# One-sample pair products issued in parts between the matmuls of a pick and of a dense layer

## The edit

The two `("gram", ...)` steps of each tile leave the lists. `gram_unit` becomes `gram_part`, which issues 32 samples instead of 64; a tile has four parts. The four parts of a block's second tile are issued inside the next block's first pick, after its 2nd, 6th, 10th and 14th matmul; those of a first tile inside the first dense layer over the pairs, after its 2nd, 5th, 8th and 11th matmul (in the first block, inside the step `("next", 0)`). The products of the last tile stay in one row. Some gather signals move to other matmuls.

```diff
--- before.py
+++ after.py
@@ -34,6 +34,9 @@
 QB = TB * Q
 UQ = 16
 UNITS = Q // UQ
+PARTS = 4
+PQ = Q // PARTS
+IN_PICK, IN_DENSE = range(1, 16, 4), range(1, 12, 3)
 NB2 = 2 * NB
 FP = 32
 K = (NF - 1) // 2
@@ -83,13 +86,13 @@
 
 
 
-STEPS = [("rows", 0, 0), ("staged", 0), ("gram", 1, 0), ("gram", 1, 1), ("staged", 1), ("pick", 0), ("rows", 0, 1),
+STEPS = [("rows", 0, 0), ("staged", 0), ("staged", 1), ("pick", 0), ("rows", 0, 1),
          ("pick", 1), ("rows", 0, 2), ("pick", 2), ("rows", 0, 3), ("pick", 3), ("rows", 0, 4), ("pick", 4),
-         ("dense", 0), ("gram", 0, 0), ("rows", 1, 0), ("gram", 0, 1), ("dense", 1), ("rows", 1, 1),
+         ("dense", 0), ("rows", 1, 0), ("dense", 1), ("rows", 1, 1),
          ("rows", 1, 2), ("dense", 2), ("rows", 1, 3), ("rows", 1, 4), ("dense", 3)]
 
 FIRST_STEPS = [("rows", 0, 0), ("own", 0), ("own", 1), ("rows", 0, 1), ("own", 2), ("rows", 0, 2), ("own", 3),
-               ("rows", 0, 3), ("own", 4), ("rows", 0, 4), ("gram", 0, 0), ("next", 0), ("gram", 0, 1), ("next", 1),
+               ("rows", 0, 3), ("own", 4), ("rows", 0, 4), ("next", 0), ("next", 1),
                ("rows", 1, 0), ("next", 2), ("rows", 1, 1), ("rows", 1, 2), ("rows", 1, 3), ("rows", 1, 4)]
 
 HIGH_AT = {None: (0, 1), ("rows", 0, 0): (2, 3), ("own", 0): (4, 5), ("own", 1): (6,), ("rows", 0, 1): (7,),
@@ -137,10 +140,10 @@
 MLP = 7
 STORES = 2 * 16
 
-SIGNALS = {("rows", 0, 0): (0,), ("pick", 0): (0, 5, 10), ("rows", 0, 1): (0,), ("pick", 1): (2, 7, 12),
+SIGNALS = {("rows", 0, 0): (0,), ("pick", 0): (0, 4, 8, 12), ("rows", 0, 1): (0,), ("pick", 1): (2, 7, 12),
            ("rows", 0, 2): (1,), ("pick", 2): (2, 7, 12), ("rows", 0, 3): (0,), ("pick", 3): (2, 7, 12),
-           ("pick", 4): (0, 5, 10, 14), ("dense", 0): (1, 3), ("rows", 1, 0): (0,), ("dense", 1): (0, 3, 6),
-           ("rows", 1, 1): (0,), ("dense", 2): (0, 2, 5), ("rows", 1, 3): (0,), ("dense", 3): (0,)}
+           ("pick", 4): (2, 7, 12), ("dense", 0): (1, 3), ("rows", 1, 0): (0,), ("dense", 1): (0, 2, 4, 6),
+           ("rows", 1, 1): (0,), ("dense", 2): (0, 4), ("rows", 1, 3): (0,), ("dense", 3): (0,)}
 FIRST_SIGNALS = {**{(kind, p): tuple(n for a in range(len(tables_of[p])) for n in (16 * a + 3, 16 * a + 11))
                     for kind, tables_of in (("own", OWN), ("next", NEXT)) for p in range(len(tables_of))},
                  **{("rows", 1, k): (0,) for k in range(len(ROWS[1]))}}
@@ -431,13 +434,15 @@
                     last = signal(b, step, a, pe.transpose(turn_ps[:, slot(b, step), a, :], rows[t][:, j, :], ident))
                 last.then_inc(group_done, 1)
 
-            def pick(b, step, x, bank, moving, a=0):
+            def pick(b, step, x, bank, moving, a=0, pairs_of=None):
 
                 for c in range(VC):
                     for m in range(SPLIT):
                         last = signal(b, step, (VC * a + c) * SPLIT + m,
                                       pe.matmul(bank, parts[:, x, m, c, :], moving[:, c, :],
                                                 start=(c == 0 and m == 0), stop=(c == VC - 1 and m == SPLIT - 1)))
+                        if pairs_of and c * SPLIT + m in IN_PICK:
+                            gram_part(*pairs_of, IN_PICK.index(c * SPLIT + m))
                 return last
 
             def pick_narrow(kind, p):
@@ -449,7 +454,8 @@
                 for a, x in enumerate(tables_of[p]):
                     pe.wait_ge(part_lo, x + 1)
                     last = pick(0, step, x, turn_ps[:, slot(0, step), 2 * a:2 * a + 2, :],
-                                onehot[(first + p) % HOT][:, :, a * NB:(a + 1) * NB], a)
+                                onehot[(first + p) % HOT][:, :, a * NB:(a + 1) * NB], a,
+                                pairs_of=(0, 0) if step == ("next", 0) and a == 0 else None)
                 last.then_inc(group_done, 1)
 
             def pick_rows(b, odd, g, n):
@@ -458,21 +464,25 @@
                 x = g if odd else SIDE + g
                 group_slot(b, step)
                 pe.wait_ge(onehot_done, PRE + SIDE * b + g + 1)
-                pick(b, step, x, turn_ps[:, slot(b, step), 0:n // P, :], hot(odd, g)[:, :, 0:n]).then_inc(group_done, 1)
-
-            def gram_unit(b, t, u):
+                pick(b, step, x, turn_ps[:, slot(b, step), 0:n // P, :], hot(odd, g)[:, :, 0:n],
+                     pairs_of=(b - 1, 1) if b and g == 0 else None).then_inc(group_done, 1)
+
+            def gram_part(b, t, part):
 
                 T = TB * b + t
-                if u == 0:
+                if part == 0:
                     pe.wait_ge(group_out, feat_end(b, t))
                     pe.wait_ge(staged_out, TB * b + t + 1)
-                wait(pe, unit_out, UNITS * T + u - 1)
-                for r in range(UQ):
+                u, r0 = part * PQ // UQ, part * PQ % UQ
+                if r0 == 0:
+                    wait(pe, unit_out, UNITS * T + u - 1)
+                for r in range(r0, r0 + PQ):
                     for s in range(S):
                         one = feat[t][:, u * UQ + r, s, :]
                         last = pe.matmul(gram_ps[s * FP:s * FP + NF, u % 2, r * NF:(r + 1) * NF], one, one,
                                          start=(r == 0), stop=True, skip_group_check=True)
-                last.then_inc(unit_done, 1)
+                if r0 + PQ == UQ:
+                    last.then_inc(unit_done, 1)
 
             def dense(run, layer, t=None):
 
@@ -507,6 +517,8 @@
                                 last.then_inc(mlp_done, 1)
                             elif t is None:
                                 signal(None, ("dense", 1), 4 * c + j, last)
+                            if t is None and 4 * c + j in IN_DENSE:
+                                gram_part(run + 1, 0, IN_DENSE.index(4 * c + j))
                 elif layer == 2:
                     for j in range(2):
                         for c in range(4):
@@ -536,7 +548,7 @@
                     elif kind == "rows":
                         turn_rows(b, *step)
                     elif kind == "gram":
-                        gram_unit(b - step[0], *step)
+                        gram_part(b - step[0], *step)
                     elif kind == "dense":
                         dense(b - 1 if len(step) == 1 else b, *step)
 
@@ -548,8 +560,8 @@
                 block_steps(2 * i - 1, 1, STEPS)
                 block_steps(2 * i, 0, STEPS)
             block_steps(BLOCKS - 1, 1, LAST_STEPS, NB)
-            for u in range(UNITS):
-                gram_unit(BLOCKS - 1, 1, u)
+            for part in range(PARTS):
+                gram_part(BLOCKS - 1, 1, part)
             for layer in (1, 2, 3):
                 dense(BLOCKS - 1, layer, 0)
             for layer in range(4):
```

## What the kernel has to compute

```python
e = stack([tbl_f[ids[:, f]] for f in range(26)], axis=1)       # 2048 x 26 x 128, tables of 1000 to 125000 rows
all_emb = concatenate([bottom[:, None, :], e], axis=1)         # 2048 x 27 x 128
gram = einsum('bfd,bgd->bfg', all_emb, all_emb)                # one 27 x 27 product for each sample
z = gram[:, triu_i, triu_j]                                    # 351 pairs for each sample
h = concatenate([z, bottom], axis=1)                           # 2048 x 479
h = maximum(h @ W_top1 + b_top1, 0)                            # 479 -> 512
h = maximum(h @ W_top2 + b_top2, 0)                            # 512 -> 256
y = h @ W_top3                                                 # 256 -> 1
```

## Baseline

| | before |
|---|---|
| median of 3 runs | 500.43 us (500.21 to 504.66) |
| profiled execution, its own time | 504.0 us |
| span of its trace | 502.1 us |
| granted TensorE clock, mean | 0.861 of full speed |
| TensorE matmul busy | 375.3 us (75%), 5636 instructions |
| VectorE busy | 207.0 us (41%) |
| ScalarE busy | 166.9 us (33%) |
| GpSimd busy | 248.6 us (50%) |
| chain of waits: PE / issue / DVE | 56% / 18% / 13% |

### Its profile

The page is one execution under the profiler, slowest core; times in us unless marked ns, Lnnn a source line. Parts: engine busy times, 40 slices in busy tenths (PEclk is TensorE's granted clock), DMA queues, the critical chain, the costliest instruction groups (busy, mean ns, idle before and its releaser), DMA issues.

```text
span 502.1 us, 12500 instructions
## 1 busy us (share of the span) xinstructions
PE 375.3 (75%) x5636; PEld 310.9 (62%) x5636; DVE 207.0 (41%) x88; ACT 166.9 (33%) x297; POOL 248.6 (50%) x264
## 2 busy tenths in 40 slices
PE   0877851885979768886959949795869949766966
PEld 0866751764867556664847737674747738765864
DVE  4988560280717225280615507190625503230000
ACT  2454042230353116331343315431353314431512
POOL 5574375365445646366446646466346646461010
PEclk9987885697779969799888959899888979877989
DMA  8998121434125412434115411434115411431110
GB/s 187 245 260 232 36 52 48 152 75 131 29 58 172 144 30 59 142 77 138 27 41 178 147 38 45 154 76 137 29 45 175 151 36 41 147 93 59 27 59 10
DMA packets 34108, 49.97 MB, mean 100 GB/s; under 512 B 21253, under 2 KB 23730, under 8 KB 33161
## 3 DMA queue, kind: packets, MB, share of 16 engines
q1 hardware_dynamic: 25214, 32.27, 21.8%
q0 software_dynamic: 8320, 16.86, 13.2%
q10 hardware_dynamic: 522, 0.07, 0.1%
HBM read 38.67 MB, written 10.49 MB: 98 GB/s over the span
## 4 chain that ended last, share of the span: by engine, by line
PE 56%; issue 18%; DVE 13%; another core or an unknown queue 5%; ACT 3%; DMA 3%; ACTq 1%; SPq 0%; DVEq 0%
PE turn_ps L439 19%; PE gram_ps L473 13%; DVE onehot L697 12%; PE mlp_ps L503 9%; PE turn_ps L431 6%; PE mlp_ps L516 6%; PE mlp_ps L487 2%; PE mlp_ps L524 1%; DVE parts L736 1%; ACT feat L576 1%; DMA work<-tbl 1%; DMA ids<-idx_own 1%; ACT feat L609 1%; ACTq L285 0%
## 5 line engine op out<-in xcount | busy, mean ns | idle before, releaser
L402 POOL DMA_INDIRECT rows<-tbl,idx x256 | 245.8, 960 | 208.3 <-PE turn_ps L439 81.0
L439 PE MATMUL turn_ps<-onehot,parts 125*128 125x512 f32 (+1 forms) x800 | 178.0, 382 | 17.5 <-DVE parts L736 7.5
L697 DVE TENSOR_TENSOR onehot<-ids,rows_at 125x4096 fp32r<-125x4096 int32 (+1 forms) x39 | 160.3, 4143 | 47.6 <-PE turn_ps L439 30.1
L439 PEld LDWEIGHTS turn_ps<-onehot,parts 125*128 125x128 f32 x800 | 142.5, 214 | 44.3 <-issue 13.1
L473 PE MATMUL gram_ps<-feat 128*27 128x27 f32 x4096 | 67.0, 215 | 86.8 <-issue 77.5
L473 PEld LDWEIGHTS gram_ps<-feat 128*27 128x27 f32 x4096 | 56.2, 128 | 101.6 <-issue 88.7
L730 DVE COPY gram<-gram_ps 128x432 f32<-128x432 f32 x32 | 19.4, 608 | 219.5 <-PE gram_ps L473 219.5
L576 ACT ACTIVATE feat<-turn_ps 128x512 f32<-128x512 f32 (+2 forms) x80 | 76.4, 988 | 78.8 <-PE turn_ps L431 57.1
L609 ACT ACTIVATE feat<-turn_ps 128x128 f32<-128x128 f32 x70 | 22.7, 433 | 112.0 <-remote 45.5
L431 PE MATMUL turn_ps<-const,rows 128*128 128x128 f32 x272 | 45.5, 295 | 17.0 <-DMA rows<-tbl,idx 13.7
L431 PEld LDWEIGHTS turn_ps<-const,rows 128*128 128x128 f32 x272 | 34.3, 150 | 25.3 <-issue 20.5
(11 more groups left out here) (22 smaller groups left out, 83.6 us busy)
## 6 DMA issues: line engine op xcount, KB each, us to landing
ids<-idx_cols SPq DMA_DIRECT2D x7, 1024.0 KB
scratch<-gram SPq DMA_DIRECT2D x7, 864.0 KB
rows<-tbl,idx POOLq DMA_INDIRECT x256
work<-tbl SPq DMA_DIRECT2D x7, 448.0 KB
scratch<-gram SPq DMA_DIRECT2D x7, 416.0 KB
pairs<-scratch SPq DMA_DIRECT2D x84, 29.2 KB
ids<-idx_cols SPq DMA_DIRECT2D x7, 256.0 KB
third<-tbl SPq DMA_DIRECT2D x3, 448.0 KB
```

Of the source, the lines that this page charges most:

```text
L402: pool.indirect_dma_start(rows[t][:, j, :], None, tables[TABLE_AT[j - 1]], bass.IndirectOffsetOnAxis(ap=idx[t][:, j - 1:j], axis=0)).then_ ...
L439: pe.matmul(bank, parts[:, x, m, c, :], moving[:, c, :], start=(c == 0 and m == 0), stop=(c == VC - 1 and m == SPLIT - 1)))
L697: dve.tensor_tensor(onehot_of, ids_of.rearrange("p (o n) -> p o n", o=1).to_broadcast((VP, VC, n)), rows_at[0:VP, :].rearrange("p (c o) -> ...
```

## Expected

The prediction took TensorE to bound the kernel, with some 75 us of gaps ahead of the pair products on the chain; removing two thirds, 50 us, with nothing for the clock, gave 451 us, range 424 to 483.

## Timing with the edit

Slower: a run takes 6.3% more time than it did.

| | before | after |
|---|---|---|
| median, ten runs of each | 501.65 us (498.61 to 504.66) | 534.37 us (530.19 to 537.65) |
| ratio to before | | 1.0635 (95% interval 1.0584 to 1.0685) |
| span of the trace | 502.1 us | 529.4 us |
| TensorE matmul busy | 375.3 us (75%) | 410.5 us (78%) |
| granted TensorE clock, mean | 0.861 | 0.852 |

The account below looks back on a forecast made before the run.

Parts of the forecast that it names:

- TensorE bounds the kernel here and its idle time sits in the products: Pair products on TensorE: 4,096 matmuls busy for 67.0 us, preceded by 86.8 us idle, all gaps on the chain setting the end.
- All 77.5 us of "issue" ahead of the products is one thing, instructions that arrive too slowly for such short matmuls: Idle time ahead of pair products: read, without proof, as slow instruction supply; matmuls could take about 3 us a tile, not 8.5.
- the single matmuls 0.7 us apart: One tile's products on TensorE: after 30 quick matmuls, single ones come with gaps, then 192 run in 2.20 us.
- The long matmuls between the parts let the supply catch up, two thirds of the gaps go, 50 us: Between runs of 32 samples: supply catches up during long matmuls, saving 50 us of some 75; some gaps stay.
- Nothing for the clock: The forecast time counts no gain or loss from TensorE's clock.
- Risk: the late indices make the last one-hot of a block late, 520 us: Late indices queue behind a later store: gaps stay, each block's last one-hot comes some 3 us late, giving about 520 us.

## Review

### Why the prediction was wrong

**The main cause.** The change lost because GpSimd's row gathers starve the short pair products, in gaps of about 0.7 us, and the change spreads the products over longer stretches. More gathers fall into these, and the long matmuls in them then run at a lower clock. With the gathers left out the old kernel took 404.8 us and the changed one 384.3: the change alone is worth 20 us. With them the two took 501.7 and 534.4 us. So the gathers cost the old kernel 97 us and the changed one 150, and these 53 us more eat the 20 and leave the 33 us of loss. The time over which a tile's products are in progress rose from 139 to 228 us in all, the number of gathers that fall into it from 54 to 95, and the gaps of 0.55 to 0.8 us ahead of the products from 73 to 128, so that there is more than one for a gather; with the gathers left out 5 and 2 of them remain.

**Where the 53 us lie.** TensorE's busy time and the idle time ahead of it, us, with gathers less without:

| group | before | after | more |
|---|---|---|---|
| pair products | 153.8 - 75.9 = 77.9 | 156.2 - 55.2 = 101.0 | 23.1 |
| pair layer | 40.4 - 39.8 = 0.6 | 61.1 - 44.9 = 16.2 | 15.6 |
| 512-column picks | 132.8 - 126.8 = 6.0 | 147.1 - 127.5 = 19.6 | 13.6 |

Together that is 52 us. In the first row 12 us are idle time and 11 us busy time, single matmuls between gaps included. The other two are long matmuls that don't starve, but now stand between gaps. The granted clock falls in stretches with gaps, and whatever shares the stretch pays; without gathers the changed kernel had 0.987 of the full clock over the run. In the old kernel the pair layer ran behind the products as one row. Three of its layers, busy time by stretch (the columns are: stretch, length, busy time and count of PE, PEld (weight loads), DVE, ACT and POOL, granted clock, DMA share, GB/s):

```profile
185.65:191.00 5.35, 5.35 (x32) 4.68 (x26) 5.23 (x3) 0.73 (x2) 2.84 (x3) 1.00 0.15 36
243.46:248.80 5.34, 5.34 (x34) 4.67 (x26) 5.21 (x3) 0.72 (x2) 2.84 (x3) 1.00 0.15 35
301.34:306.70 5.36, 5.36 (x29) 4.69 (x26) 5.25 (x3) 0.74 (x2) 2.83 (x3) 1.00 0.14 36
```

The same three layers with their parts, in the changed kernel:

```profile
180.30:200.00 19.70, 14.26 (x282) 10.18 (x281) 1.01 (x2) 1.96 (x3) 7.57 (x8) 0.65 0.13 32
241.80:259.70 17.90, 12.20 (x282) 8.78 (x281) 0.99 (x2) 1.96 (x3) 7.07 (x8) 0.81 0.13 33
303.10:320.40 17.30, 13.55 (x283) 9.54 (x282) 1.04 (x2) 1.96 (x3) 5.69 (x7) 0.70 0.11 28
```

The layer had the whole clock (1.00, that is 2.4 GHz) in these stretches, and with its parts 0.65 to 0.81 of it, a mixture of 2.4 and 1.2 GHz. Between its parts stand three runs of six matmul records: one takes 1.56 us at 2.4 GHz and 2.93 us at 1.2. Of the 21 such runs of the seven layers, 11 took 2.7 to 2.93 us, with a granted clock of about 0.5 in just that time; at up to 1.37 us more for each that is 15 us. Over the run its matmuls went from a mean of 399 to 500 ns. With the products of each block's first tile put back into rows of their own, and the rest of the change kept, the layer's matmuls are at 394 ns again and the loss shrinks from 6.4% to 2.7%.

**Step by step.**

- *TensorE bounds the kernel here and its idle time sits in the products:* right. Products, gaps and picks stand one behind the other on the chain that sets the end.
- *All 77.5 us of "issue" ahead of the products is one thing, instructions that arrive too slowly for such short matmuls:* this is the step that failed. It is two things at least. The larger is gathers: gaps of 0.55 to 0.8 us, 50 us in all from start to start, of which 5 of 73 remain when the gathers are left out. Supply is the smaller: 10 longer gaps, 18 us, that begin within 1.5 us of the start of a transfer on the instruction queue (without gathers 16 such, 31 us); the rest was not sorted. The change did remove the gaps of supply: without gathers only 3.7 us of them are left, in the last tile, and with gathers all gaps over 0.8 us went from 49 to 15 us. But it added as much in short gaps, 34 us. The two kinds differ in shape, and the single matmuls 0.7 us apart were named in the prediction and not followed up. GpSimd's timeline of the same stretch points to the gathers: its last one there starts at 198.99 us, and from 201.56 us on 192 matmuls run without a gap. "Issue" only says that the profile saw no releaser.
- *The long matmuls between the parts let the supply catch up, two thirds of the gaps go, 50 us:* without gathers it is 20 us. With them a part behind four picks mostly runs 45 to 51 of its 64 records and then stops. As I read it, without a test, the long matmuls fill the queue ahead of a part, and the queue is shorter than a part.
- *Nothing for the clock:* this is 15 to 16 us in the pair layer and some 6 us in the busy time of the picks (the picks' other 8 us are waits), together about the 20 us that the change is worth without gathers. It is paid by the long matmuls that the change put between the gaps.
- *Risk: the late indices make the last one-hot of a block late, 520 us:* on the right side, but not by this way. With the indices loaded well ahead the kernel still took 529.3 us, and the wait ahead of the fifth pick stayed at 2.2 us; without gathers it is 0.27 us.

The Trainium skill bears on two of these. "Runtime: NRT & Kernel Launch", section "Instruction fetch mechanics", has TensorE's instructions arrive in blocks of 256 over a queue that the sequencer drives itself, and calls the fetch hidden. The trace agrees on the blocks (44 transfers, 0.72 MB, for 11,272 matmuls and weight loads) and not on "hidden": in the old kernel without gathers the gaps at such transfers add up to 31 us. "TensorE: Matmul & The Clock Gate", section "Architectural detail: the array is 16× 32×32, not 1× 128×128", gives TensorE a queue of 64 instructions. No run here shows that depth: with a weight load for each matmul record, the 24 to 56 records that run before a row's first gap in the kernel before (the last tile aside) are 48 to 112 instructions.

**What stays open.** Why a gather stops TensorE's stream is not settled. Gathers with an eighth of the bytes left 115 of 128 gaps, so that it is hardly the data. Whether it is the writing of the descriptors, their reading, or the way by which instructions arrive was not tried. The loss of 2.7% that is left when only the parts inside the pick are kept is put down to gathers only by its count of short gaps (101) and was not isolated. Moving the releases of the gathers out of the two stages made it worse (558.6 us), so this placement at least doesn't help: at 1.25 us each, the 32 gathers of a block take 40 us, and only the later parts of a stage got free of them. The changed kernel with the old list of signals was not run, so what the moved signals alone cost is open.

### What to carry to other kernels

Before filling "issue" gaps with work, lay the other engines' timelines beside them and ask whether each gap follows something: gaps that follow an event (here a gather on GpSimd) move with it, while gaps that come with the fetching of instructions can be hidden by spacing (here 31 us of them fell to 3.7 without gathers). Then see which clock the stretch has: long matmuls put between starved short ones run at the clock of the starved stretch, so the price is paid on work that was not slow. And a signal that paces another engine is part of the schedule: here it released a gather one matmul ahead of the run that the gather starves.

### What the runs showed of the hardware

- While GpSimd issues indirect gathers of 128 rows (0.95 us each on GpSimd, 1.25 us from start to start in a row), runs of 12 ns matmuls stop in gaps of about 0.7 us: 73 in the kernel before and 128 in the changed one, and 5 and 2 without gathers. Long matmuls don't show it: ahead of all other TensorE instructions, picks of 250 ns among them, there are 4 and 7 gaps of that length in the whole run.
- In long rows of gathers other engines too are released late. In the changed kernel GpSimd issued seven gathers in a row from 221.15 to 229.59 us; the third pick's matmuls ended at 229.4 us by the trace, and VectorE and ScalarE, which by the program's order both wait for that end, went on at 231.24 and 231.17 us. With at least twelve gathers in a row (in the kernel with the releases moved out of the two stages) a ScalarE copy began at 244.34 us, 9 us after the end of the transposes that it copies. With the gathers left out, the wait ahead of the fifth pick, which by the program's order hangs on these releases, is 0.27 us, in place of 1.98 us in that stretch of the changed kernel. What holds them up was not isolated.
